# Splitting the residual of the first norm, and moving the root among ScalarE's rows

## What was changed

The residual of a block is added in two instructions of half a tile each. VectorE's order in a block becomes: second half of the residual, statistics, first half of the next block's residual, reciprocal, shift. The first half waits on a new semaphore, which ScalarE raises after four of its eight rows. ScalarE finds the root of the next block after six of its rows, ahead of the last two; the first block's root stands alone ahead of the loop. The last hunk names the new semaphore, one for each of the two buffers.

```diff
--- before.py
+++ after.py
@@ -1281,15 +1281,17 @@
 
         @block.vector
         def _(dve):
-            def add_residual(n, i, b, last, kept):
-                dve.wait_ge(s["sums_loaded"][b], i * 16 + 16)
-                if not kept:
-                    dve.wait_ge(s["x_loaded"][b], (i - g.EARLY // 2) * 16 + 16 * (len(pieces) if last else 1))
-
-                dve.wait_ge(s["normed"][b], i)
-                dve.scalar_tensor_tensor(out=total[b][:, :], in0=sums_in[b][:, :], scalar=0.0,
-                                         in1=block_of(g, kept, n, x_in[b]),
-                                         op0=ALU.max, op1=ALU.add).then_inc(s["residual_added"][b], 1)
+            def add_residual(n, i, b, last, kept, h):
+                if h == 0:
+                    dve.wait_ge(s["sums_loaded"][b], i * 16 + 16)
+                    if not kept:
+                        dve.wait_ge(s["x_loaded"][b], (i - g.EARLY // 2) * 16 + 16 * (len(pieces) if last else 1))
+
+                dve.wait_ge(s["half_normed" if h == 0 else "normed"][b], i)
+                cols = slice(h * HALF, (h + 1) * HALF)
+                return dve.scalar_tensor_tensor(out=total[b][:, cols], in0=sums_in[b][:, cols], scalar=0.0,
+                                                in1=block_of(g, kept, n, x_in[b])[:, cols],
+                                                op0=ALU.max, op1=ALU.add)
 
             def measure_rows(n, i, b):
                 dve.wait_ge(s["residual_added"][b], i + 1)
@@ -1305,41 +1307,53 @@
                                          in1=inverse[b][:, :, :], op0=ALU.mult,
                                          op1=ALU.mult).then_inc(s["shifts_ready"], 1)
 
-            def body(n, i, b, then):
+            def body(n, i, b, last, kept, then):
+                add_residual(n, i, b, last, kept, 1).then_inc(s["residual_added"][b], 1)
                 measure_rows(n, i, b)
                 if then:
-                    add_residual(*then)
+                    add_residual(*then, 0)
                 find_shifts(n, b)
 
-            add_residual(0, 0, 0, False, KEPT)
-            for first, end, kept in ((0, g.EARLY // 2 - 1, KEPT), (g.EARLY // 2 - 1, g.EARLY // 2, NOT_KEPT),
-                                     (g.EARLY // 2, g.BLOCKS // 2 - 1, NOT_KEPT)):
+            add_residual(0, 0, 0, False, KEPT, 0)
+            for first, end, kept, following in ((0, g.EARLY // 2 - 1, KEPT, KEPT),
+                                                (g.EARLY // 2 - 1, g.EARLY // 2, KEPT, NOT_KEPT),
+                                                (g.EARLY // 2, g.BLOCKS // 2 - 1, NOT_KEPT, NOT_KEPT)):
                 for i in loop(dve, first, end):
-                    body(i * 2, i, 0, (i * 2 + 1, i, 1, False, KEPT if first < g.EARLY // 2 else NOT_KEPT))
-                    body(i * 2 + 1, i, 1, (i * 2 + 2, i + 1, 0, False, kept))
-            body(g.BLOCKS - 3, g.BLOCKS // 2 - 1, 0, (g.BLOCKS - 2, g.BLOCKS // 2 - 1, 1, False, NOT_KEPT))
-            body(g.BLOCKS - 2, g.BLOCKS // 2 - 1, 1, (g.BLOCKS - 1, g.BLOCKS // 2, 0, True, NOT_KEPT))
-            body(g.BLOCKS - 1, g.BLOCKS // 2, 0, None)
+                    body(i * 2, i, 0, False, kept, (i * 2 + 1, i, 1, False, kept))
+                    body(i * 2 + 1, i, 1, False, kept, (i * 2 + 2, i + 1, 0, False, following))
+            n, i = g.BLOCKS - 1, g.BLOCKS // 2
+            body(n - 2, i - 1, 0, False, NOT_KEPT, (n - 1, i - 1, 1, False, NOT_KEPT))
+            body(n - 1, i - 1, 1, False, NOT_KEPT, (n, i, 0, True, NOT_KEPT))
+            body(n, i, 0, True, NOT_KEPT, None)
 
         @block.scalar
         def _(act):
             def body(n, i, b, last, kept):
                 x1_rows = block_of(g, kept, n, x1[b])
+
+                def norm_rows(first, end):
+                    for r in range(first, end):
+                        row = slice(r * D, (r + 1) * D)
+                        last_row = act.activation(x1_rows[:, row], total[b][:, row], ACT.Identity,
+                                                  bias=minus_mean[b][:, r, :], scale=inverse[b][:, r, :])
+                    return last_row
+
+                act.wait_ge(s["shifts_ready"], n + 1)
+
+                if not kept:
+                    act.wait_ge(s["x1_stored"][b], i * 16)
+                norm_rows(0, ROWS // 2).then_inc(s["half_normed"][b], 1)
+                norm_rows(ROWS // 2, ROWS - 2)
+                if not last:
+                    find_root(n + 1)
+                norm_rows(ROWS - 2, ROWS).then_inc(s["normed"][b], 1)
+
+            def find_root(n):
                 act.wait_ge(s["row_moments"], n + 1)
-
-                act.wait_ge(s["shifts_ready"], n)
                 act.activation(root[:, :, :], row_moments[:, :, 1:2], ACT.Sqrt,
                                bias=g.eps_col[:, 0:1]).then_inc(s["rooted"], 1)
-                act.wait_ge(s["shifts_ready"], n + 1)
-
-                if not kept:
-                    act.wait_ge(s["x1_stored"][b], i * 16)
-                for r in range(ROWS):
-                    row = slice(r * D, (r + 1) * D)
-                    last_row = act.activation(x1_rows[:, row], total[b][:, row], ACT.Identity,
-                                              bias=minus_mean[b][:, r, :], scale=inverse[b][:, r, :])
-                last_row.then_inc(s["normed"][b], 1)
-
+
+            find_root(0)
             over_early_blocks(g, act, body)
 
         @block.gpsimd
@@ -2245,7 +2259,7 @@
             update_nodes(g, nodes, k - 1)
             pass_messages(g, messages, k, g.sums[(k + 1) % 2][:, :])
         clear()
-        finish_messages(g, sems("f", "sums_loaded x_loaded x1_stored residual_added normed",
+        finish_messages(g, sems("f", "sums_loaded x_loaded x1_stored residual_added half_normed normed",
                                 "row_stats row_moments rooted inverted shifts_ready"))
         attend(g, sems("t", "gathered numbers_ready result_ready same_ready offsets_loaded edges_loaded "
                             "windows_loaded target_rows_found target_rows_picked edges_turned "
```

More of the change, by code:

```diff
@@ L1327, in body @@
                 x1_rows = block_of(g, kept, n, x1[b])
-                act.wait_ge(s["row_moments"], n + 1)
-                act.wait_ge(s["shifts_ready"], n)
-                act.activation(root[:, :, :], row_moments[:, :, 1:2], ACT.Sqrt,
-                               bias=g.eps_col[:, 0:1]).then_inc(s["rooted"], 1)
+                def norm_rows(first, end):
[4 more added lines that the diff above has]
+                    return last_row
                 act.wait_ge(s["shifts_ready"], n + 1)
@@ L1336, in body @@
                     act.wait_ge(s["x1_stored"][b], i * 16)
-                for r in range(ROWS):
-                    row = slice(r * D, (r + 1) * D)
-                    last_row = act.activation(x1_rows[:, row], total[b][:, row], ACT.Identity,
-                                              bias=minus_mean[b][:, r, :], scale=inverse[b][:, r, :])
-                last_row.then_inc(s["normed"][b], 1)
+                norm_rows(0, ROWS // 2).then_inc(s["half_normed"][b], 1)
[4 more added lines that the diff above has]
+            def find_root(n):
+                act.wait_ge(s["row_moments"], n + 1)
+                act.activation(root[:, :, :], row_moments[:, :, 1:2], ACT.Sqrt,
+                               bias=g.eps_col[:, 0:1]).then_inc(s["rooted"], 1)
+            find_root(0)
             over_early_blocks(g, act, body)
```

## What the kernel has to compute

```python
def _layernorm(x, axis=-1, eps=1e-05):
    m = jnp.mean(x, axis=axis, keepdims=True)
    v = jnp.var(x, axis=axis, keepdims=True)
    return (x - m) / jnp.sqrt(v + eps)
...
x = _layernorm(x + _L0_gnn_ref(x, src, dst, ..., 3), axis=-1)
x = _layernorm(x + _L1_gnn_ref(x, edge_index, edge_attr_128, ...), axis=-1)
```

## Baseline

| what | value |
|---|---|
| median of 3 runs | 5310.53 us |
| lowest, highest | 5309.2, 5317.88 us |
| the profiled execution's own time | 5303.13 us |
| its span in the profile | 5301.3 us |
| PE busy | 4543.1 us (86%) |
| POOL busy | 3233.3 us (61%) |
| DVE busy | 2923.1 us (55%) |
| ACT busy | 1786.1 us (34%) |

### One profiled run, no edit

One profiled execution on the slowest core, in us unless ns is written; L12 is line 12 of the kernel. 1 busy time (PEld: TensorE's weight loads), 2 busy tenths in 40 slices (PEclk: granted clock), 3 DMA queues, 4 the chain that ended last, 5 costly groups with the idle time before them and its releaser, 6 DMA issues. The chain is left out here.

```text
span 5301.3 us, 118273 instructions
## 1 busy us (share of the span) xinstructions
PE 4543.1 (86%) x29424; PEld 3660.2 (69%) x29424; DVE 2923.1 (55%) x8277; ACT 1786.1 (34%) x3641; POOL 3233.3 (61%) x3577
## 2 busy tenths in 40 slices
PE   7799999987999999888999999206999999569953
PEld 6677777767777777686777777105888898444433
DVE  3345544533444545434545544576777676765577
ACT  2222222222222222232222222464444444223367
POOL 1488888842888888616888888115888888000034
PEclk9999999999999999999999999657999999889965
DMA  7788888878778778697878888577999999550257
GB/s 264 226 186 186 186 185 187 186 196 281 153 156 156 155 156 155 130 313 176 156 156 155 156 156 156 158 278 183 195 193 193 192 193 183 165 197 0 90 198 277
DMA packets 722928, 962.64 MB, mean 182 GB/s; under 512 B 98375, under 2 KB 602758, under 8 KB 722854
## 3 DMA queue, kind: packets, MB, share of 16 engines
q0 software_dynamic: 315568, 455.80, 44.6%
q1 hardware_dynamic: 403910, 504.85, 31.9%
q10 hardware_dynamic: 3376, 1.12, 0.1%
HBM read 580.16 MB, written 381.22 MB: 181 GB/s over the span
## 5 line engine op out<-in xcount | busy, mean ns | idle before, releaser
L742 POOL DMA_DIRECT2D sums<-window_sums_m x1176 | 1081.7, 1409 | 148.2 <-issue 82.6
L674 POOL DMA_INDIRECT gathered_m<-sums,numbers_m x784 | 785.1, 1001 | 259.4 <-issue 246.1
L1090 ACT COPY window_sums_m<-ps_sum_m 128x512 f32<-128x512 f32 x588 | 315.7, 589 | 1407.4 <-PE ps_sum_m L1031 1397.8
L1017 PE MATMUL ps_turn_m<-target_row_m,windows_m 128*128 128x128 f32 x4704 | 624.4, 276 | 0.0
L973 PE MATMUL ps_msg_m<-Wm2n_sb,hidden_m 128*128 128x128 f32 x4704 | 579.5, 276 | 2.7 <-issue 2.7
L1017 PEld LDWEIGHTS ps_turn_m<-target_row_m,windows_m 128*128 128x128 f32 x4704 | 575.7, 193 | 0.0
L1031 PE MATMUL ps_sum_m<-messages_m,spread_m 128*128 128x128 f32 x4704 | 573.6, 275 | 2.4 <-DVE messages_m L1145 2.4
L1133 DVE TENSOR_SCALAR hidden_m<-ps_hidden_m,bm_col 128x512 f32<-128x512 f32 x294 | 220.9, 751 | 604.1 <-PE ps_hidden_m L963 604.1
L1145 DVE TENSOR_TENSOR messages_m<-ps_msg_m,bm2n_all 128x512 f32<-128x512 f32 x294 | 203.3, 691 | 635.5 <-PE ps_msg_m L973 635.5
L959 PE MATMUL ps_hidden_m<-turned_m,Wm_sb 128*128 128x512 f32 x1176 | 553.3, 593 | 0.0
L963 PE MATMUL ps_hidden_m<-turned_m,Wm_sb 128*128 128x512 f32 x1176 | 552.6, 592 | 0.0
(11 more groups left out here) (181 smaller groups left out, 7242.6 us busy)
## 6 DMA issues: line engine op xcount, KB each, us to landing
sums<-window_sums_m POOLq DMA_DIRECT2D x588, 128.0 KB
sums<-window_sums_m POOLq DMA_DIRECT2D x294, 192.0 KB
sums_in_u<-sums SPq DMA_DIRECT2D x98, 512.0 KB, 4.0
sums<-new_sums_u POOLq DMA_DIRECT2D x98, 512.0 KB, 4.4
windows_m<-sums SPq DMA_DIRECT2D x392, 128.0 KB
near_offsets_m<-near_table SPq DMA_DIRECT2D x294, 128.0 KB
windows_m<-sums SPq DMA_DIRECT2D x196, 192.0 KB
attn_sums<-zeros SPq DMA_DIRECT2D x99, 272.0 KB, 3.0
```

What stands on the lines that cost most here:

```text
L674: pool.indirect_dma_start(out=into, out_offset=None, in_=table, in_offset=bass.IndirectOffsetOnAxis(ap=index, axis=0)).then_inc(s["gathere ...
L742: pool.dma_start(window_of(table, bases[j], j), rows_in, accum_op=ALU.add).then_inc(s["scattered"][b][j], 16)
L1017: mm = pe.matmul(to, windows[b][:, FIRST[j] + c, :], target_row[b][:, FIRST[j] + c, :], start=(c == 0), stop=(c == SPANS[j] - 1))
L1090: last = act.copy(window_sums[b][:, 4 * u:4 * u + 4, :].rearrange("p c f -> p (c f)"), ps_sum[u][:, :])
```

## Expected

The prediction took a ring of waits between VectorE and ScalarE to bound the early blocks and the DMA engines the late ones; gains of 14 and 3 us sum to 17, so 5310.5 - 17 = 5294 us, range 5284 to 5305.

## Measured

About level: a run takes 0.42% less time than it did.

The kernel with the change takes 5288.38 us (median of 5 runs, 5286.85 to 5299.26) against 5311.44 us for the kernel before (5 runs beside it, 5309.2 to 5317.88). The ratio is 0.9958, 95% interval 0.9944 to 0.9973: it is faster by 0.4%, some 23 us, and by the interval 14 to 30 us. The profiled execution is the slowest of the five, 5299.26 us, with a span of 5297.7 us; that of the kernel before is 8 us faster than its median, so the two spans differ by 3.6 us only, and the traces are compared stage by stage.

A forecast was written before the change was run, and what follows sets the result against it.

The forecast's parts named there:

- ring of waits between VectorE and ScalarE: First norm, early blocks: eight rows, whole residual, reciprocal, shift, next block's first row, 5.06 us; the change breaks it.
- new ring: First norm: second half of a residual waits for the last rows behind the next block's root; 4.57 us a block.
- early term: First norm, 28 early blocks: 4.57 us against 5.06 us each, a gain of 0.5 us a block, 14 us.
- sum of 17 us for the norm: First norm: 14 us from the early blocks and 3 us from the late ones.
- late term: First norm, 21 late blocks: from about 4.9 us to 4.75 each, hardly below 4.5 with busy DMA engines; 3 us gained.
- warning of late loads: Late blocks: loads come late on crowded queues, blocks of 6 us lose 23 us against 14 gained, 5320 us; slower 0.04.

## Looking back

### Why the prediction was right in direction and size, and where it missed

**The cause of the gain.** The kernel is 23 us faster (5288.4 against 5311.4 us, ratio 0.9958, interval 0.9944 to 0.9973). The traces show 15 and 17 us of it, all in the first norm, and their cause: the residual in two halves breaks the ring of waits between VectorE and ScalarE that set the early blocks (the first 28 of 49, whose result stays in SBUF): eight rows, whole residual, reciprocal, shift, next rows, 5.04 us a block. The 28 early steps went from 141.2 to 123.8 us. With the split alone, and the root back ahead of the rows, they took 118.6 us; with the root's move alone 153.0 us. So in the early blocks the split brings all of the gain and more, and the other half of the change, the root among ScalarE's rows, takes about 5 us of it back. The time of the whole kernel doesn't show these 5 us: it took 5286.9 us with the split alone (ratio 0.9947, interval 0.993 to 0.9964).

**The new ring was right.** The prediction said that the last two rows, which now stand behind the next block's root, close a new ring: aggregation, root, two rows, second half of the residual, statistics. It gave 4.57 us; measured were 4.42 on average. The terms of one block in the trace are 0.67, 0.21, 1.03, 0.73 and 1.80 us, and two terms were too large: the next row starts 0.21 us after the root, not 0.28, as one activation begins before the one ahead of it (recorded with 0.30 us) has ended, and two rows, with the time until VectorE starts on the half that waits for them, take 1.03 us, not 1.09. That the ring sets the pace was shown by putting four rows behind the root in place of two: the early steps grew from 4.42 to about 5.19 us, by 0.77 us for two rows, that is 0.385 us a row. The Trainium skill ("ScalarE: Activation LUTs", Rules for kernel authors) budgets about 0.3 us per activation whose bias is a pointer operand (a column read from SBUF) and 0.83 ns per element, which for a row of 128 would be an estimate of 0.41 us. Here the scale is such a column too, and the trace records 0.48 us for one row; the 0.385 us by which rows follow each other are less, as each begins before the one ahead of it has ended.

**The early term was too small.** The prediction counted 14 us for the early blocks, 0.5 us each; measured were 17.4 us (141.2 - 123.8), 0.62 us each, the difference being mostly the ring's shorter length. With the late blocks, which gave nothing or lost 2.5 us, its sum of 17 us for the norm met the 15 and 17 us of the traces because the two misses went opposite ways, and that is luck. The medians lie 23 us apart.

**The late term missed.** The prediction took the DMA engines as the limit of the 21 late blocks (those whose x is loaded too), no less than 4.5 us each, put them at 4.75 us and counted a gain of 3 us. They took 5.00 us in one trace and 4.87 in another, against 4.88 before: no gain. What failed was the choice of the limit: the wait for a store was in no term. The 0.90 by which the prediction called the DMA engines busy was that of a 50 us stretch; over all late blocks of the kernel before it was 0.84. Late rows are written to one of two buffers, and a buffer is free when its store has landed. In one block of the changed kernel 3.99 us pass from the first row to the store's issue, and 6.65 us from there to the next rows in that buffer, together 10.64 us for two blocks, 5.3 us each. ScalarE's wait for stores, 1.9 us in the late stretch before, was 26.1 us after, and 4.2 us more where the first late rows wait for stores of early blocks, which the semaphore asks for though these stores read another tile. With four buffers in place of two, and the late blocks written one by one for ScalarE and GpSimd, this wait was gone and the late blocks fell to 4.65 us, with the DMA engines 0.92 busy at 328 GB/s instead of 0.85 at 304; so they had room. Whether they would hold the blocks at 4.5 us stays open, as no run came that low. The kernel as a whole was not seen to gain from the four buffers (5291.1 us). The Trainium skill ("Trainium Kernel Development and Optimization", Best Practices) says "Double-buffer for performance"; the trace shows two buffers to be enough at the old pace of the ring and too few at the new one.

**The warning of late loads did not come true.** The strongest way to a slower time was that loads would arrive late. In the late stretch of the changed kernel VectorE waited for no load at all; it was the store that came late. In the two kernels with shorter late blocks loads were waited for: 5.5 us in 85 us with the four buffers (4.65 us a block), and 9.6 us in 92 us with the split alone (4.79 us a block, 19.8 us of waiting for stores). The blocks of 6 us that the warning named were the average in neither.

**What is open.** In two traces of the changed kernel the first norm is 15 and 17 us shorter than in the trace of before; the medians differ by 23 and, run again, 21 us. The stretch behind the norm differs by 2 us at most. The stretch ahead of it, which the change doesn't touch, ended at 3357 us in the one trace of the kernel before and at 3369 and 3373 us in the two of the changed kernel. But that one execution was 8 us faster than the median of its kernel, and the two of the changed kernel 11 and 5 us slower than theirs, so the traces don't show where the other 4 to 8 us of the medians come from.

### What to carry to other kernels

Where two engines pass work around a ring, follow the program order of both engines and write down every ring, also those that the change closes: an instruction put between two others delays all that stand behind it, and whoever waits for the last of them pays. Here splitting the work that stood between two engines was worth 23 us in early and 2 us in late blocks of the trace, and moving the root as well lost some 5 us of the early part. Before a ring is shortened, compare the landing time of the stores with the time in which their buffer comes round again at the new pace.

### What was not expected of the hardware

With no wait for ScalarE left, VectorE showed an idle time of 0.33 us before the first instruction of every second block, with nothing that it waited for (steps of 4.02 and 4.38 us in turn, with the split alone). It falls where the loop's body of two blocks begins again; that the loop's end causes it was not tried. In the kernel before and with the whole change it does not show in the pace: their early steps are 5.06 and 5.07 us, and 4.41 and 4.44 us, and VectorE waits for ScalarE's rows in every block. With the root's move alone the early steps are 5.40 and 5.60 us in turn: every second time the statistics start 0.47 us after the start of the shift instead of 0.27, at the same place of the loop.
